# Nine one-hot tables, a gather ring of two tiles, shared zeroing, and the last tile's layers in halves

## The chip, the cores and the metric

The kernel runs on one core of one Trainium2 chip. The metric is the device time of one execution in microseconds (us). Three executions of the kernel before took 116.82, 116.73 and 115.96 us, a median of 116.73 us. The execution that was profiled took 116.79 us; its span, from the first to the last thing that the trace shows, is 114.9 us.

## The reference, cut to what matters

```python
e = jnp.stack([tbl_0[ids[:, 0]], ..., tbl_25[ids[:, 25]]], axis=1)         # 512 x 26 x 128, float32
combined = concatenate((dense[:, None, :], e), axis=1)                      # 27 features of 128 numbers
interactions = einsum('bfd,bgd->bfg', combined, combined)                   # all dot products of a sample
z = concatenate((dense, interactions[:, iu, ju]), axis=1)                   # the 351 pairs above the diagonal
h = concatenate([z, dense], axis=1)                                         # 607 columns
h = maximum(h @ W_top1 + b_top1, 0)                                         # 607 -> 512
h = maximum(h @ W_top2 + b_top2, 0)                                         # 512 -> 256
y = h @ W_top3                                                              # 256 -> 1
```

There are 512 samples. Eight tables have 1000 rows, nine have 1250, eight have 12500 and one has 125000; every row holds 128 floats. The smallest tables need not be gathered: a row of a table can be picked by a matrix product with a one-hot matrix.

## The kernel before, in words

The 512 samples are four tiles of 128. A sample's 27 features are "slots": slot 0 is the dense one, slot s is table s-1. `features_T` holds all features with the 128 numbers on the partitions, 32 places a sample.

**The look-up stage.** `HOT` names eight slots whose tables (1000 rows, eight chunks of 125 rows) are loaded whole. For table h TensorE first spreads the ids over the partitions (`spread_ids`, L587, two matmuls into `dots_ps`), VectorE compares them with row numbers (`one_hot`, L505, seven of the eight chunks in two instructions) and ScalarE makes the last chunk (`one_hot_tail`, L451 and L454). ScalarE rounds the table to the type float32r (`split_table`, L391, `table_hi`), VectorE takes the rest (`low_part`, L515, `table_lo`), and TensorE multiplies both parts with the one-hot chunks (`look_up`, L611, 16 matmuls of 512 columns into `mlp_ps`). ScalarE then moves the 128x512 result into `features_T` (`move_hot`). `onehot` has one set of chunks, `table_hi` and `table_lo` have two. So table h+1 is compared only as table h's chunks are used, and ScalarE splits table h+2 only when table h has been used up.

**The gathers.** The 18 other tables are gathered by GpSimd, one indirect DMA for each table and tile (L383, 72 in all), in five groups a tile. TensorE transposes a group (`turn_group`, L622) and ScalarE moves it (`move_group`).

**The pairs and the layers.** For each tile TensorE computes all dot products, two samples a matmul (`multiply_pairs`, L649: 58 columns of weights, 52 moved columns), in four parts; ScalarE and VectorE copy them into `pairs_T` after the second and the fourth (`spread`, L391 and L283, eight small copies each). The last four slots' blocks of pairs go out to DRAM and back in a packed form (`spread_dram`, L357, and `packed_T`, L363, on SP's queue). Layer 1 sums five chunks, three of pairs, one packed and the dense one (`layer1`, L686, four float32 matmuls of 128 weight columns and 128 moved columns each); layer 2 is eight such matmuls (L700), layer 3 two with one weight column (L709). ScalarE and VectorE apply the ReLUs (L430, L435, L520). In the trace every float32 matmul but a transpose is two MATMUL instructions. The last tile's pairs come in two passes: an early one for the slots above 12 (`EARLY`, L643) and a late one for the rest (`LATE`, L649).

**What sets the order.** Each engine runs in program order. `STEPS`, a list written out by hand, gives the order of all these steps; TensorE walks it, and ScalarE and VectorE walk their share of it. Semaphores tie them. Ahead of the walk VectorE zeroes `pairs_T` (L530), makes constants and `ids_rows` (L540), compares table 0 and zeroes `w1_pairs` and `w1_packed` (L544, L545).

## Time and profile before

| | us |
|---|---|
| median of three executions | 116.73 |
| profiled execution | 116.79 |
| its span | 114.9 |
| look-up stage, to the end of the last table's matmuls | to 52.9 |
| from there to the last copy of the result | 52.9 to 113.3 |
| result out and end | 113.3 to 114.9 |

The page gives for each engine its busy time, and in 40 slices of the span the busy tenths of each. A row of the timeline gives the start, the time from the start of the first to the end of the last instruction that it merges, the engine, the line, what is written and read, and in brackets how long the engine had been idle and who ended that. Matmuls overlap, so what one costs in a stream is the spacing of the starts: of n merged instructions the time less the length of one, divided by n-1.

### The profile page before, as it was taken

To read this page: it belongs to the slowest core of one execution; us is meant where nothing else is said; L and a number is where in the kernel's file an instruction comes from. 1 tells how busy PE (TensorE), PEld (TensorE's weight loads), DVE (VectorE), ACT (ScalarE), POOL (GpSimd) and SP (SyncE) were. 2 spreads that over 40 slices of the span, in tenths; PEclk is the share of its full clock that TensorE was granted. 3 is DMA by queue.
4 is the path that set the end of the run, shared out by engine and by line. 5 is a ranking of instruction groups with operands and counts; after the bars stand their busy time and mean duration, and the time that the engine had idled before them with its cause. 6 is when DMAs were issued, how large, how long until landed. Compare 5 with 4: busy or idle time off the path is not lost.

```text
span 114.9 us, 3014 instructions
## 1 busy us (share of the span) xinstructions
PE 98.6 (86%) x1229; PEld 80.9 (70%) x1229; DVE 70.3 (61%) x133; ACT 75.3 (66%) x155; POOL 70.5 (61%) x79
## 2 busy tenths in 40 slices
PE   0268969899999899997987989899999897999892
PEld 0127747676868476775976968799999675988780
DVE  4779899989999999980454029607280054509121
ACT  7683069599999949796599029937288254829230
POOL 2777777677767776777777677677777760000000
PEclk9999999999999999999999999999999999999999
DMA  2899879998776221121122422233115211210000
GB/s 46 228 229 226 204 161 241 297 286 241 187 222 146 87 65 46 49 71 46 51 63 70 129 72 66 78 113 86 47 46 160 74 50 24 74 39 11 0 6 4
DMA packets 8700, 12.46 MB, mean 108 GB/s; under 512 B 2324, under 2 KB 5900, under 8 KB 8686
## 3 DMA queue, kind: packets, MB, share of 16 engines
q1 hardware_dynamic: 6382, 7.54, 24.6%
q0 software_dynamic: 2304, 4.72, 16.1%
q8 instruction: 10, 0.16, 0.6%
q14 instruction: 4, 0.03, 0.1%
HBM read 11.21 MB, written 1.05 MB: 107 GB/s over the span
## 4 chain that ended last, share of the span: by engine, by line
PE 41%; DVE 15%; issue 12%; ACT 11%; POOL 9%; DMA 7%; another core or an unknown queue 4%; ACTq 0%
PE mlp_ps L686 11%; POOL gathered L383 9%; DVE onehot L505 9%; PE dots_ps L649 8%; PE mlp_ps L611 7%; ACT pairs_T L391 5%; PE mlp_ps L700 5%; DMA gathered<-in_tbl_dram,ids_sb 5%; PE turn_ps L622 4%; ACT features_T L391 3%; PE dots_ps L643 3%; DVE pairs_T L283 3%; DVE table_lo L515 3%; DMA ids_sb<-in_ids_dram 2%
## 5 line engine op out<-in xcount | busy, mean ns | idle before, releaser
L383 POOL DMA_INDIRECT gathered<-in_tbl_dram,ids_sb x72 | 69.7, 967 | 23.3 <-issue 21.6
L283 DVE COPY pairs_T<-dots_ps 26x112 f32<-26x112 f32 (+4 forms) x80 | 19.6, 245 | 29.8 <-PE dots_ps L649 9.2
L505 DVE TENSOR_TENSOR onehot<-dots_ps,row_number 125x2048 fp32r<-125x2048 f32 (+1 forms) x16 | 31.6, 2015 | 1.9 <-PE dots_ps L587 1.4
L391 ACT ACTIVATE pairs_T<-dots_ps 26x112 f32<-26x112 f32 (+4 forms) x80 | 18.7, 234 | 17.5 <-PE dots_ps L649 5.4
L611 PE MATMUL mlp_ps<-onehot,table_hi 125*128 125x512 f32 x64 | 26.3, 432 | 2.5 <-DVE onehot L505 2.5
L611 PE MATMUL mlp_ps<-onehot,table_lo 125*128 125x512 f32 x64 | 24.7, 407 | 0.0
L391 ACT ACTIVATE features_T<-turn_ps 128x512 f32<-128x512 f32 (+1 forms) x21 | 20.7, 1029 | 1.1 <-PE turn_ps L622 1.1
L611 PEld LDWEIGHTS mlp_ps<-onehot,table_hi 125*128 125x128 f32 x64 | 12.9, 204 | 8.4 <-issue 5.4
L649 PE MATMUL dots_ps<-features_T 128*58 128x52 f32 x512 | 16.0, 217 | 1.4 <-issue 1.2
L649 PEld LDWEIGHTS dots_ps<-features_T 128*58 128x58 f32 x512 | 14.6, 133 | 2.9 <-issue 1.7
L611 PEld LDWEIGHTS mlp_ps<-onehot,table_lo 125*128 125x128 f32 x64 | 12.8, 200 | 2.6
L622 PE MATMUL turn_ps<-ident,gathered 128*128 128x128 f32 x72 | 11.4, 278 | 2.8 <-DMA gathered<-in_tbl_dram,ids_sb 2.4
L686 PE MATMUL mlp_ps<-pairs_T,w_pairs 128*128 128x128 f32 x96 | 12.2, 279 | 0.5 <-DVE pairs_T L283 0.4
L686 PEld LDWEIGHTS mlp_ps<-pairs_T,w_pairs 128*128 128x128 f32 x96 | 11.3, 192 | 0.9 <-ACT pairs_T L391 0.6
L622 PEld LDWEIGHTS turn_ps<-ident,gathered 128*128 128x128 f32 x72 | 8.3, 141 | 5.1 <-DMA gathered<-in_tbl_dram,ids_sb 3.9
L587 PE MATMUL dots_ps<-ids_rows,pick 26*125 26x512 f32 x16 | 6.7, 504 | 5.1 <-DVE ids_rows L540 5.1
L451 ACT ACTIVATE onehot<-dots_ps,minus_row 125x512 fp32r<-125x512 f32 x8 | 5.5, 686 | 8.2 <-PE mlp_ps L611 8.2
L515 DVE TENSOR_TENSOR table_lo<-table_sb,table_hi 125x512 fp32r<-125x512 f32 x16 | 10.2, 678 | 0.5 <-ACT table_hi L391 0.5
L391 ACT ACTIVATE table_hi<-table_sb 125x1024 fp32r<-125x1024 f32 x8 | 8.4, 1047 | 2.6 <-DMA table_sb<-in_tbl_dram 2.6
L391 ACT ACTIVATE features_T<-mlp_ps 128x512 f32<-128x512 f32 x8 | 8.9, 1108 | 0.9 <-PE mlp_ps L611 0.9
L520 DVE TENSOR_SCALAR h_T<-mlp_ps,cols_sb 128x128 f32<-128x128 f32 x12 | 3.8, 348 | 8.2 <-PE mlp_ps L686 5.3
L700 PE MATMUL mlp_ps<-h_T,w_sb 128*128 128x128 f32 x64 | 8.1, 279 | 0.3 <-ACT h_T L430 0.3
(38 smaller groups left out, 63.7 us busy)
## 6 DMA issues: line engine op xcount, KB each, us to landing
table_sb<-in_tbl_dram SPq DMA_DIRECT2D x8, 448.0 KB
gathered<-in_tbl_dram,ids_sb POOLq DMA_INDIRECT x72, 3.5
spread_dram<-pairs_T SPq DMA_DIRECT2D x4, 256.0 KB, 2.4
w_sb<-in_W_top_dram SPq DMA_DIRECT2D x1, 512.0 KB, 5.8
table_sb<-in_tbl_dram SPq DMA_DIRECT2D x8, 52.0 KB
dense_sb<-in_r_dense_features_dram SPq DMA_DIRECT2D x1, 256.0 KB, 6.7
w_dense<-in_W_top_dram SPq DMA_DIRECT2D x1, 256.0 KB
w_back<-in_W_top_dram SPq DMA_DIRECT2D x1, 256.0 KB
```

Of the source, the lines that this page charges most:

```text
L283: last = copy(pairs_T[SLOTS * f0:SLOTS * f0 + rows, chunks.start:end, samples], src.rearrange("p b f -> p f b"))
L383: nc.gpsimd.indirect_dma_start(gathered[:, t, place[s], :], None, tables[s - 1], bass.IndirectOffsetOnAxis(ap=ids_sb[:, t, s - 1:s], axis= ...
L391: return nc.scalar.activation(dst, src, ACT.Copy)
L451: nc.scalar.activation(x, ids_ps(1, h), ACT.Abs, bias=minus_row[:, i:i + 1]).then_inc(s_distance, 1)
L505: nc.vector.tensor_tensor(onehot[:, chunks.start:chunks.stop, :], ids_ps(0, h).unsqueeze(1).to_broadcast(shape), row[:, chunks.start:chunk ...
L515: nc.vector.tensor_tensor(table_lo[:, h % SPLIT_BUFS, chunks, :], table_sb[:, h % TABLE_BUFS, chunks, :], table_hi[:, h % SPLIT_BUFS, chun ...
L587: last = nc.tensor.matmul(ids_ps(e, h), pick[:, s:s + 1].to_broadcast([NT, HP]), ids_rows[:, :], start=True, stop=True)
L611: last = nc.tensor.matmul(mlp_ps[:, h % 2, :], part[:, h % SPLIT_BUFS, c, :], onehot[:, c, :], start=(c == 0 and first), stop=(c == n - 1 ...
L622: last = nc.tensor.transpose(turn_ps[:, k % 2, i, :], gathered[:, t, place[s], :], ident[:, :])
L649: last = nc.tensor.matmul(dots_view(p, half)[2 * SLOTS * g:2 * SLOTS * g + rows, place, :, 0:COLS], x.rearrange("p w s -> p (w s)")[:, 1:1 ...
L686: last = nc.tensor.matmul(h1_sum(c), w[:, c * P:(c + 1) * P], x[:, tile_cols(t)], start=first and c % 2 == 0, stop=final, skip_group_check ...
L700: last = nc.tensor.matmul(h2_sum(m), w2_sb[:, c, m * P:(m + 1) * P], h1_T[:, c, t % 2, :], start=(c == 0), stop=(c == C1 - 1))
```

## The change

Slot 4, a table of 1250 rows (ten chunks), joins the one-hot tables as the second of nine; 17 are gathered (68 gathers). `gathered` holds two tiles, so the gathers of tiles 2 and 3 wait until the group that had their place is transposed. `onehot` has two sets. Table 0 is not split: it is multiplied as float32 (`WHOLE`). ScalarE takes over zeroing two of the seven blocks of `pairs_T`, and `w1_packed`, before anything else; it no longer zeroes two groups of the last tile. The last tile's five groups are six. `STEPS` is another list. The late pass moves 24 columns instead of 52. The last tile's layers 1, 2 and 3 run twice, for 64 samples each; the second half has its sums in free banks of `dots_ps`.

```diff
-HOT = [2, 9, 13, 18, 19, 20, 25, 26]
-GROUPS = [(14, 17, 1), (21, 24, 1), (10, 12, 1), (4, 8, 2), (1, 7, 2)]
+WHOLE = 1
+HOT = [2, 4, 9, 13, 18, 19, 20, 25, 26]
+GROUPS = [(14, 17, 1), (21, 24, 1), (10, 12, 1), (6, 8, 2), (1, 7, 2)]
+LAST_GROUPS = GROUPS[:-1] + [(1, 3, 2), (5, 7, 2)]
-TABLE_BUFS, SPLIT_BUFS = 3, 2
+TABLE_BUFS, SPLIT_BUFS, ONEHOT_BUFS = 3, 2, 2
+GATHERED_BUFS = 2
+ZERO_BY_ACT = 5
...
-    compares = [[range(c, min(c + 4, n - 1)) for c in range(0, n - 1, 4)] for n in hot_chunks]
+    compares = [[range(0, n // 2), range(n // 2, n - 1)] for n in hot_chunks]
+    n = hot_chunks[-1]
+    compares[-1] = [range(0, 4), range(4, n - 2), range(n - 2, n - 1)]
...
-        STEPS += layer1(3, "packed", 0, 1, 2) + [("layer2", 3)] + [("layer3", 3)]
+        STEPS += layer1_half(0, 2, 1) + [("layer3", 2)] + layer1_half(0, "packed") + layer1_half(1, 1)
...
+            slots = SLOTS // 2 if p == LATE else SLOTS
+            x = dots_ps[:, (2 * p + half) % 2, 0:PER_QUAD * slots]
...
+        def samples_of(t, *half):
+            return slice(half[0] * P // 2, (half[0] + 1) * P // 2) if half else slice(0, P)
+        def sum_bank(i, t, *half):
+            return dots_ps[:, i, BANK:2 * BANK] if half == (1,) else mlp_ps[:, i, :]
...
+                    if t >= GATHERED_BUFS:
+                        old = t - GATHERED_BUFS
+                        pool.wait_ge(s_turned, turn("group", old, min(g, len(groups_of[old]) - 1)) + 1)
...
-                if h >= SPLIT_BUFS:
+                if h - SPLIT_BUFS >= WHOLE:
                     act.wait_ge(s_onehot_used, chunks_before[h - SPLIT_BUFS + 1])
...
+            zero(pairs_T[:, ZERO_BY_ACT:CHUNKS, :]).then_inc(s_pairs_zeroed, 1)
+            zero(w1_packed[:, :].unsqueeze(1)).then_inc(s_w1_zeroed, 1)
...
+                    if h < WHOLE:
+                        last = nc.tensor.matmul(mlp_ps[:, h % 2, :], table_sb[:, h % TABLE_BUFS, c, :], x.bitcast(F32),
+                                                start=c == 0, stop=c == n - 1)
...
+                        rows, cols = SLOTS + NF - 1, PACK if p == LATE else COLS
```

The start of VectorE, before (L530 to L515; `row_number` is made in between):

```order
L530 MEMSET pairs_T 128x3584
...
L540 CAST ids_rows<-ids_rows_int 26x512 [waits s_ids_rows_int]
L505 TENSOR_TENSOR onehot<-dots_ps,row_number 125x2048 [waits s_ids_spread,s_row_number]
L505 TENSOR_TENSOR onehot<-dots_ps,row_number 125x1536
L515 TENSOR_TENSOR table_lo<-table_sb,table_hi 125x512 [waits s_hi]
L515 TENSOR_TENSOR table_lo<-table_sb,table_hi 125x512
L544 MEMSET w_pairs 128x1536
L545 MEMSET w_packed 124x512
L515 TENSOR_TENSOR table_lo<-table_sb,table_hi 125x512 [waits s_hi]
L515 TENSOR_TENSOR table_lo<-table_sb,table_hi 125x512
L505 TENSOR_TENSOR onehot<-dots_ps,row_number 125x2048 [waits s_onehot_used,s_ids_spread]
```

and after the change:

```order
L565 MEMSET pairs_T 128x2560
...
L575 CAST ids_rows<-ids_rows_int 26x512 [waits s_ids_rows_int]
L576 MEMSET w_pairs 128x1536
L538 TENSOR_TENSOR onehot<-dots_ps,row_number 125x2048 [waits s_ids_spread,s_row_number]
L538 TENSOR_TENSOR onehot<-dots_ps,row_number 125x1536
L538 TENSOR_TENSOR onehot<-dots_ps,row_number 125x2560 [waits s_ids_spread]
L538 TENSOR_TENSOR onehot<-dots_ps,row_number 125x2048
L548 TENSOR_TENSOR table_lo<-table_sb,table_hi 125x640 [waits s_hi]
L548 TENSOR_TENSOR table_lo<-table_sb,table_hi 125x640
L548 TENSOR_TENSOR table_lo<-table_sb,table_hi 125x512 [waits s_hi]
L548 TENSOR_TENSOR table_lo<-table_sb,table_hi 125x512
L538 TENSOR_TENSOR onehot<-dots_ps,row_number 125x2048 [waits s_onehot_used,s_ids_spread]
```

Two tables are compared in a row, the first has no low part, and the zeroing of `w1_pairs` (printed as `w_pairs`) stands ahead of the first compare. From there on both lists repeat two low parts and two compares a table.

TensorE from the first table on, before:

```order
L587 MATMUL dots_ps<-ids_rows,pick 125x512 x2
L569 MATMUL turn_ps<-ident,rows_sb 128x8
L587 MATMUL dots_ps<-ids_rows,pick 125x512 x2
L611 MATMUL mlp_ps<-onehot,table_hi 128x512 x8
L611 MATMUL mlp_ps<-onehot,table_lo 128x512 x8
L622 MATMUL turn_ps<-ident,gathered 128x128 x8
L587 MATMUL dots_ps<-ids_rows,pick 125x512 x2
```

and after:

```order
L622 MATMUL dots_ps<-ids_rows,pick 125x512 x2
L604 MATMUL turn_ps<-ident,rows_sb 128x8
L622 MATMUL dots_ps<-ids_rows,pick 125x512 x2
L646 MATMUL mlp_ps<-onehot,table_sb 128x512 x8
L663 MATMUL turn_ps<-ident,gathered 128x128 x4
L622 MATMUL dots_ps<-ids_rows,pick 125x512 x2
```

Sixteen matmuls in float32r have become eight in float32 that read `table_sb` itself; behind them four transposes stand where there were eight, and then the ids of the third table are spread.

TensorE's end, after the change, from the last of the late parts on (`dots_ps` is the second half's sums here):

```order
L690 MATMUL dots_ps<-features_T 58x2x12 x16
L727 MATMUL dots_ps<-dense_T,w_dense 128x64 x4
...
L727 MATMUL mlp_ps<-packed_T,w_packed 128x64 [waits s_packed_3]
L727 MATMUL mlp_ps<-packed_T,w_packed 128x64 x3
L727 MATMUL dots_ps<-pairs_T,w_pairs 128x64 [waits s_pairs_dve,s_pairs_act]
...
L727 MATMUL dots_ps<-packed_T,w_packed 128x64 [waits s_packed_3]
...
L741 MATMUL mlp_ps<-h_T,w_sb 128x64 [waits s_h1_relu_act]
...
L741 MATMUL dots_ps<-h_T,w_sb 128x64 [waits s_h1_relu_act]
```

The last tile's layer 1 was 20 matmuls of 128 moved columns and is 40 of 64; its layer 2 was 8 and is 16. The weights of each are still 128 columns wide.

## Rows read from the trace of the kernel before

**Rows 1.** The page: busy tenths of TensorE and VectorE, and the clock, in 40 slices.

```profile
PE   0268969899999899997987989899999897999892
...
DVE  4779899989999999980454029607280054509121
...
PEclk9999999999999999999999999999999999999999
```

**Rows 2.** Windows of the two stages: busy us (instructions) by engine, clock, DMA.

```profile
6.50:52.90 46.40, 42.64 (x178) 31.51 (x178) 43.34 (x35) 35.86 (x44) 35.42 (x37) 1.00 0.66 168
52.90:113.40 60.50, 54.60 (x1052) 48.70 (x1049) 23.45 (x92) 35.05 (x109) 31.44 (x34) 1.00 0.22 61
```

**Rows 3.** Timeline of VectorE in the look-up stage; the columns are explained above.

```profile
1.56 3.04 DVE L530 MEMSET pairs_T<- 128x3584 f32 x1 [1.56 <-PEq L744]
...
6.50 3.96 DVE L505 TENSOR_TENSOR onehot<-dots_ps,row_number 125x2048 fp32r<-125x2048 f32 x2 [1.41 <-PE dots_ps L587]
...
41.52 3.95 DVE L505 TENSOR_TENSOR onehot<-dots_ps,row_number 125x2048 fp32r<-125x2048 f32 x2
45.39 1.28 DVE L515 TENSOR_TENSOR table_lo<-table_sb,table_hi 125x512 fp32r<-125x512 f32 x2
46.59 3.95 DVE L505 TENSOR_TENSOR onehot<-dots_ps,row_number 125x2048 fp32r<-125x2048 f32 x2
```

**Rows 4.** Timeline of TensorE in the look-up stage.

```profile
8.94 3.75 PE L611 MATMUL mlp_ps<-onehot,table_hi 125*128 125x512 f32 x8 [1.31 <-DVE onehot L505]
12.49 2.89 PE L611 MATMUL mlp_ps<-onehot,table_lo 125*128 125x512 f32 x8
...
17.31 0.72 PE L587 MATMUL dots_ps<-ids_rows,pick 26*125 26x512 f32 x2
...
18.30 0.39 PE L611 MATMUL mlp_ps<-onehot,table_lo 125*128 125x512 f32 x1
18.52 0.39 PE L611 MATMUL mlp_ps<-onehot,table_hi 125*128 125x512 f32 x1
```

**Rows 5.** The chain that ended last, its step from the last table's matmuls.

```profile
49.02 3.90 PE mlp_ps L611 x16
```

**Rows 6.** Timeline of ScalarE: the second table's split.

```profile
9.92 1.06 ACT L391 ACTIVATE table_hi<-table_sb 125x1024 fp32r<-125x1024 f32 x1 [1.24 <-DMA table_sb<-in_tbl_dram]
```

**Rows 7.** Instruction groups by form: weight loads (PEld) of float32, busy us, mean ns.

```profile
L649 PEld LDWEIGHTS dots_ps<-features_T 128*58 128x58 f32 x512 | 14.6, 133 | 2.9 <-issue 1.7 <-ACT features_T L391 0.4
...
L686 PEld LDWEIGHTS mlp_ps<-pairs_T,w_pairs 128*128 128x128 f32 x96 | 11.3, 192 | 0.9 <-ACT pairs_T L391 0.6 <-issue 0.2
...
L709 PEld LDWEIGHTS turn_ps<-h_T,cols_sb 128*1 128x1 f32 x16 | 1.0, 82 | 0.8 <-DVE h_T L520 0.4
```

**Rows 8.** Timeline of TensorE after the look-up stage.

```profile
54.08 1.92 PE L649 MATMUL dots_ps<-features_T 128*58 128x52 f32 x64 [0.83 <-issue]
...
56.41 1.06 PE L686 MATMUL mlp_ps<-dense_T,w_dense 128*128 128x128 f32 x8
...
61.05 0.66 PE L622 MATMUL turn_ps<-ident,gathered 128*128 128x128 f32 x4 [1.15 <-DMA gathered<-in_tbl_dram,ids_sb]
...
104.84 0.60 PE L709 MATMUL turn_ps<-h_T,cols_sb 128*1 128x128 f32 x4
...
106.96 2.92 PE L686 MATMUL mlp_ps<-pairs_T,w_pairs 128*128 128x128 f32 x24 [0.43 <-DVE pairs_T L283]
```

**Rows 9.** Waits: the early pass's matmuls, us in total, times, longest.

```profile
PE dots_ps L643 <- issue: 1.2, 2, 0.8
```

**Rows 10.** Timeline of SP's queue: a tile's pairs to DRAM and back.

```profile
61.66 0.40 SPq L357 DMA_DIRECT2D spread_dram<-pairs_T  x1
64.34 2.69 SPq L363 DMA_DIRECT2D packed_T<-spread_dram  x4
```

**Rows 11.** Timeline of GpSimd: the first and the last of 72 gathers.

```profile
3.09 1.10 POOL L383 DMA_INDIRECT gathered<-in_tbl_dram,ids_sb  x1 [1.70 <-DMA ids_sb<-in_ids_dram]
...
93.45 0.94 POOL L383 DMA_INDIRECT gathered<-in_tbl_dram,ids_sb  x1 [0.30 <-issue]
```

More of the change, by code:

```diff
@@ L87, in dlrm_tower @@
     assert sorted(HOT + fetched) == list(range(1, NF))
-    assert all(s < PACK for slots in group_slots[EARLY_GROUPS:] for s in slots)
+    assert all(s < PACK for slots in group_slots[LAST][EARLY_GROUPS:] for s in slots)
     with ExitStack() as ctx:
@@ L182, in dlrm_tower @@
         s_out = sem("s_out")
-        N_PADS = 1 + NG - EARLY_GROUPS
         def group(t, g):
@@ L214, in dlrm_tower, with layer1_half @@
-        STEPS += [("layer3", 1)] + group(3, 3) + [("layer2", 2)] + group(3, 4) + layer1(3, "dense")
-        STEPS += part(LATE, 0) + part(LATE, 1) + part(LATE, 2) + part(LATE, 3) + [("layer3", 2)]
-        STEPS += layer1(3, "packed", 0, 1, 2) + [("layer2", 3)] + [("layer3", 3)]
-        chunks_of = [[step[2] for step in STEPS if step[:2] == ("layer1", t)] for t in range(TILES)]
-        assert all(sorted(map(str, x)) == sorted(map(str, [*range(WIDE), "dense", "packed"])) for x in chunks_of)
+        def layer1_half(half, *chunks):
+            return [("layer1", LAST, q, half) for q in chunks]
@@ L224, in dlrm_tower @@
+        PARTS_OF = [(t,) for t in range(LAST)] + [(LAST, 0), (LAST, 1)]
+        chunks_of = {part: [step[2] for step in STEPS if step[0] == "layer1" and (step[1], *step[3:]) == part]
+                     for part in PARTS_OF}
+        assert all(sorted(map(str, x)) == sorted(map(str, [*range(WIDE), "dense", "packed"])) for x in chunks_of.values())
         TURNS = [step for step in STEPS if step[0] in ("rows", "dense", "group", "layer3")]
@@ L593, in look_up @@
                     spread_ids(h + 1)
[L595 removed]
+                if h < WHOLE:
+                    pe.wait_ge(s_table[h], 32)
+                else:
+                    pe.wait_ge(s_hi, h - WHOLE + 1)
                 if h >= 2:
                     pe.wait_ge(s_hot_moved, h - 1)
[L600 to L614 removed]
@@ L685, in layer1 @@
                         w, x = w1_pairs[:, q, :], pairs_T[:, q, :]
-                    last = nc.tensor.matmul(h1_sum(c), w[:, c * P:(c + 1) * P], x[:, tile_cols(t)],
+                    last = nc.tensor.matmul(h1_sum(c, t, *half), w[:, c * P:(c + 1) * P], x[:, columns(t, *half)],
                                             start=first and c % 2 == 0, stop=final, skip_group_check=True)
```

247 lines of the change are left out of this document (130 added, 117 removed).

## The prediction, made before the changed kernel ran

> **What bounds the kernel now.** I read the page's slices first, then the windows of the two stages, the timelines of VectorE and TensorE in the look-up stage, TensorE's timeline behind it with its idle brackets, and at last the weight loads by form.
>
> The slices show two kernels in one [rows 1]. Up to 52.9 us VectorE's tenths are nearly all 9. After that TensorE's are, and VectorE is often idle. The windows say it in numbers [rows 2]: from 6.5 to 52.9 VectorE is busy 43.34 of 46.4 us, from 52.9 to 113.4 TensorE is busy 54.60 of 60.5 us. In the look-up stage a table costs VectorE two compares and two low parts, and the starts repeat every 5.07 us (46.59 less 41.52) [rows 3]: 3.87 us of compares (45.39 less 41.52) and 1.20 us of low parts. TensorE needs 3.65 us for a table's 16 matmuls (0.23 apart), 0.65 for the ids before them and 0.1 for each transpose, some 4.8 us [rows 4], so it keeps up. The stage ends 3.9 us after the first compare of the last table [rows 5]. Behind it each microsecond of TensorE work is on the path, less what idle time can be filled.
>
> **The look-up stage, step by step.** VectorE's first memset shrinks from 3584 to 2560 elements, which gives 0.87 us (two sevenths of 3.04) [rows 3]. The memset of `w1_pairs` now runs while TensorE spreads the ids, a wait of 1.41 us. So the first compare starts at 5.7 us, not 6.5. The cost of the zeroing on ScalarE is nothing: it adds about 1.7 us (by 3.04 us for 3584 elements) behind its first zeroing, and its first work that others need, the second table's split, starts at 9.92 only because of the DMA [rows 6]. If that cover were gone, at most those 1.7 us would be late. The larger second table, a quarter more bytes, lands perhaps 1 us later; its low part is not due before 14.5.
>
> VectorE then compares table 0 to 9.6 us and the ten-chunk table to 14.5 (nine chunks for seven, 4.97 us), and its low parts (a quarter larger) and the third table's take it to 17.2. Here it must wait, for two reasons that the order rows show.
>
> First, the third table's ids are spread only behind the float32 table 0 on TensorE. No row has a float32 matmul of 512 columns. The lower bound is the float32r price, 0.23 us each warm (a table's 16 in 3.9 us [rows 5]). The nearest row is float32 with a single weight column: four instructions in 0.60 us, spacing 0.11 us for 128 columns [rows 8], two instructions a matmul, so 0.87 us for 512 columns. I take that, as the type is the same. The start of TensorE is slower still: the first table's low parts, eight in 2.89 us, begin 0.43 us apart and would take 3.4 us at that pace, so the last are as close as later ones, 0.23 [rows 4]. The profile's clock row prints full speed throughout [rows 1], but the spacings are those of 1.2 and of 2.4 GHz. The change comes near 14.4 us, 5.4 us after TensorE's unbroken work began at 8.94. After the change unbroken work begins at 7.9, when the first compare is done, so I put the switch at 12.5 to 13.3. Then three of the eight matmuls cost 1.74 us, five 0.87, and table 0 ends at 17.1, with four transposes and the ids at 18.2. VectorE waits 1.1 us.
>
> Second, `table_hi` still has two buffers. The fourth table's split waits until the ten-chunk table is used up: 20 matmuls at 0.23 us from 18.3, so 22.9; split 1.05 us, 24.1. VectorE has been idle since its compare ended at 22.2: 1.9 us. The second one-hot set does not help there. From 24.1 the 5.07 us cycle runs undisturbed: its split comes an iteration early and TensorE's 4.8 us fit. The ninth table's low part starts at 24.1 + 5 x 5.07 = 49.4, its first compare ends at 52.8, and 3.9 us later, at **56.7**, the stage ends. It ended at 52.9: **3.8 us later**. The bounds are 53.7 (no waits, the float32r price) and 58 (slow clock to the end of table 0).
>
> **The stage behind it.** The moved columns of the last tile's layers are halved, the weights are not. Layer 1 goes from 40 to 80 instructions, layer 2 from 16 to 32. What does one with 128 weight columns and 64 moved ones cost? At 128 and 128 the spacing is 0.112 us (eight in 1.06 us) [rows 8]. With one weight column and 128 moved it is 0.109. So both the weights and the moved columns could set it. The pairs tell them apart: 58 weight columns, 52 moved, 64 instructions that go in pairs in 1.92 us, 53 ns a pair. That is 0.48 of 112; the weights' share is 0.45, the moved columns' 0.41. The weight loads themselves take 82, 133 and 192 ns for 1, 58 and 128 columns [rows 7], 0.87 ns a column above a fixed part, 110 ns for 128. They overlap a matmul before them only as far as that lasts. So I take 0.112 us for 64 moved columns, the upper bound; the lower is half, 0.055. The half-width layers add 56 instructions at 0.112: **6.3 us**. The late pass keeps its 58 weight columns and its time, though it moves 24 columns for 52.
>
> By the Trainium skill, page "TensorE: Matmul & The Clock Gate", section "LDWEIGHTS (loading the stationary operand)", a weight load takes P / 1.2 ns by its columns P, 107 ns for 128; the trace's 110 agrees, and by that figure the estimate for the layers would be 6.0 us. The same page's section "Back-to-back issue gap" gives N / 2.4 + 2.5 ns for N moved columns, 29 ns for 64; float32 here costs twice its figure for 128, so the estimate by it is 58 ns and almost nothing for the layers.
>
> What is saved: three transposes of the 43 behind the look-up (0.3 us), and idle time. TensorE is idle for 5.9 of the stage's 60.5 us [rows 2]. The largest pieces that I see are 1.15 us for a gather, 0.43 for the last copies and 0.83 at the start [rows 8], and 1.2 us put down to issue in the early pass [rows 9]. The new list has work in place of all but three: at the start 0.5 us stays, because ScalarE's move of the last table is still waited for; the 1.2 us stay; and 0.3 us I leave for the last ReLUs. So **3.9 us** go. Late next would be the gathers, the packed pairs and the copies. The gathers, 1.25 us apart [rows 11], end four earlier, at 88.5, and the order wants none before it lands. The ring never waits: tile 2's first gather is the 35th, at 45.5, and its place is read near 18; tile 3's is the 52nd, at 66.7, its place read before 45. The way to DRAM and back takes 5.4 us to the last issue and 0.8 to its landing [rows 10]: the first tile's comes 0.35 us late at most, the last one's just as it is due. The late pass's copies, the last thing before layer 1's last chunks now, lie beside matmuls of the other half.
>
> Sum of this stage: + 6.3 - 0.3 - 3.9 = + 2.1. Both stages: 3.8 + 2.1 = **+ 5.9 us** on the profiled 116.79, so 122.7; the median of the runs lies 0.06 under that execution, which gives **122.6 us**. A measurement of this kernel tells about 1% from no change.
>
> **The rivals.**
>
> *The price goes by moved columns (faster).* If an instruction with 64 moved columns costs 55 ns, the layers add nothing, 6.3 us less; and the late pass, two halves of 1.8 us [rows 8], falls by half, 1.8 less. That gives 114.5 us. It decides: with the late pass scaling alike, the kernel is 1% faster once the 64-column spacing is under about 63 ns. For it: float32r matmuls of 512 columns do go by columns. Against it: the pairs' 53 ns, where moved columns alone would leave 45. By the skill's rule on gaps this would happen. Chance 0.18.
>
> *VectorE doesn't wait in the look-up stage.* If the clock is up early and the float32 matmuls are cheaper, the stage ends at 53.7: 119.6 us. Against it is the buffer of `table_hi`, which is there at any clock. Chance 0.10.
>
> *More stops than I see.* TensorE's program grows, and the gaps put down to issue [rows 9] may come more often; ScalarE's queue may delay a move. 125.5 us. Chance 0.10.
>
> *Both savings at once*, or an order so much better that other losses vanish: 111.5 us. Chance 0.03.
>
> **The numbers.** My forecast has 0.59, at 120 to 125 us. The range of 8 in 10 leaves out most of the first rival and of the last: 116.5 to 125.5. Faster by over 1%: 0.16 of the first rival and 0.03, 0.19. Within 1%: 0.02 of the first and 0.07 where half of each saving comes true, 0.09. Slower: 0.72.
>
> **What would show it.** In the changed kernel's timeline: the first compare at 5.7; table 0's float32 instructions 0.43 us apart once the clock is up; VectorE idle before the third table's compare and the fourth's low part; the look-up stage's end at 56.7; eight 64-column instructions in 1.06 us, not 0.6; the half pass of the late pairs in 1.8 us, not 1; no gather waited for. I am wrong if the 64-column spacing is near 55 ns, or if the look-up stage ends before 54.

## The result, and the profile after

The changed kernel takes **123.41 us**, the median of four executions (123.18 to 124.08), beside 116.78 us for the kernel before in the same comparison (115.96 to 117.53, four executions). The ratio is 1.058, with a 95% interval of 1.050 to 1.066: it is slower by about 6%. The prediction was 122.6 us, in a range of 116.5 to 125.5. Some executions of every kernel run some per cent slower at a lower granted clock; the medians here are of all executions, the ratios leave those out. The execution that was profiled took 123.18 us, and its span is 121.2 us, 6.3 more than before.

The page of the changed kernel, first its busy times, then slices of the span, as in [rows 1]; one slice is 3.0 us here:

```profile
PE 110.7 (91%) x1307; PEld 89.4 (74%) x1307; DVE 74.7 (62%) x139; ACT 76.6 (63%) x163; POOL 68.6 (57%) x76
...
PE   0379999999999999699899999998799999999993
...
DVE  5999968499999978997068703670280556430120
...
PEclk9999999999999999999999999999999999999999
...
GB/s 54 194 257 243 115 4 262 270 272 283 234 218 206 195 93 83 56 53 58 43 69 50 139 82 43 80 120 83 46 55 123 26 5 92 23 6 0 0 0 1
```

VectorE's row has three dents in the look-up stage (6, 8 and 4 in the sixth to eighth slice, which hold two waits, 7 and 8 in the 15th and 16th) that [rows 1] hasn't. The DMA row says something about them: in the sixth slice it moved 4 GB/s, with tables still to be loaded. TensorE's row is fuller than before, up to its end.

A window of the changed kernel; each engine's busy us (instructions), in the order PE, PEld, DVE, ACT, POOL, then the clock, the DMA share and GB/s. It goes from the end of the look-up stage, which is the end of the last table's last matmul (shown below it), to the end of the last copy of the result, as the 52.9 to 113.3 of the kernel before:

```profile
58.57:119.59 61.02, 58.94 (x1109) 54.22 (x1106) 24.02 (x95) 35.29 (x114) 24.88 (x27) 1.00 0.20 53
```

```profile
58.18 0.39 PE L653 MATMUL mlp_ps<-onehot,table_lo 125*128 125x512 f32 x1
```

The look-up stage now ends at 58.57 instead of 52.92: **5.7 us later**. The second stage takes 61.02 us instead of the 60.41 that it took from 52.92 to 113.33: **0.6 us more**. TensorE has 4.4 us more to do in it (58.94 for 54.59) and is idle 3.7 us less (2.08 for 5.82).

VectorE's timeline in the look-up stage:

```profile
5.63 8.81 DVE L538 TENSOR_TENSOR onehot<-dots_ps,row_number 125x2048 fp32r<-125x2048 f32 x4
14.36 2.74 DVE L548 TENSOR_TENSOR table_lo<-table_sb,table_hi 125x640 fp32r<-125x640 f32 x4
18.51 3.96 DVE L538 TENSOR_TENSOR onehot<-dots_ps,row_number 125x2048 fp32r<-125x2048 f32 x2 [1.41 <-issue]
24.34 1.29 DVE L548 TENSOR_TENSOR table_lo<-table_sb,table_hi 125x512 fp32r<-125x512 f32 x2 [1.87 <-ACT table_hi L430]
...
45.95 1.29 DVE L548 TENSOR_TENSOR table_lo<-table_sb,table_hi 125x512 fp32r<-125x512 f32 x2 [1.25 <-ACT table_hi L430]
```

Three brackets are the three dents. The first two are the ones that the prediction named (the first is put down to issue, but the third table's ids are spread until 18.42, and the compare starts behind them). The third stands 21.6 us behind the second, where it saw an undisturbed cycle.

TensorE's timeline at the start, and what ended its largest idle times behind the look-up stage:

```profile
7.99 9.34 PE L646 MATMUL mlp_ps<-onehot,table_sb 125*128 125x512 f32 x16
17.16 0.60 PE L663 MATMUL turn_ps<-ident,gathered 128*128 128x128 f32 x4
17.70 0.72 PE L622 MATMUL dots_ps<-ids_rows,pick 26*125 26x512 f32 x2
...
59.75 3.62 PE L690 MATMUL dots_ps<-features_T 128*58 128x52 f32 x128 [0.51 <-issue]
...
85.45 1.16 PE L727 MATMUL mlp_ps<-packed_T,w_packed 124*128 124x128 f32 x8 [0.98 <-DMA packed_T<-spread_dram]
```

Table 0's sixteen float32 instructions hold TensorE for 9.2 us, and the third table's ids come right behind the four transposes. No gather is waited for, but one is only just in time. The chain that ended last goes through it: it landed at 72.26, and the transposes started at 72.31, right behind the matmuls ahead of them. The last row of the three is the landing of the packed pairs that TensorE then waited for at 85.45:

```profile
69.19 3.07 DMA gathered<-in_tbl_dram,ids_sb
72.31 0.66 PE turn_ps L663 x4
...
83.13 2.28 DMA packed_T<-spread_dram
```

The third dent, followed back through ScalarE's timeline, the chain of waits and SP's queue:

```profile
44.85 1.06 ACT L430 ACTIVATE table_hi<-table_sb 125x1024 fp32r<-125x1024 f32 x1 [2.17 <-DMA table_sb<-in_tbl_dram]
```

```profile
31.08 13.74 DMA table_sb<-in_tbl_dram
```

```profile
17.36 0.31 SPq L355 DMA_DIRECT2D table_sb<-in_tbl_dram  x1
```

and the same load in SP's queue of the kernel before:

```profile
11.68 0.31 SPq L319 DMA_DIRECT2D table_sb<-in_tbl_dram  x1
```

ScalarE was idle until the eighth table landed, 13.74 us after its load was issued. The row at 17.36 shows where the DMA lost its lead: SP issued three tables by 5.69 and then nothing until 17.36, because the fourth table takes table 0's place in `table_sb`, and table 0 is read by the slow float32 matmuls to the end. In the kernel before the last reader of table 0 was VectorE's low part, and the place was free at 11.68. So the DMA had nothing to move near 16 us, and from there on it worked at 218 to 283 GB/s for six slices, weight loads among the tables.

### The profile page after: what moved, and what is told of

It is laid out like the page before. It is cut to its first block, busy times and chain, and to the rows that moved or that the text cites. A ratio compares the mean times of both kernels' runs of the same rounds, so it can differ in the third digit from the quotient of the medians.

```text
span 121.2 us, 3188 instructions
## 1 busy us (share of the span) xinstructions
PE 110.7 (91%) x1307; PEld 89.4 (74%) x1307; DVE 74.7 (62%) x139; ACT 76.6 (63%) x163; POOL 68.6 (57%) x76
## 4 chain that ended last, share of the span: by engine, by line
PE 51%; DMA 21%; POOL 9%; DVE 5%; issue 5%; SPq 4%; ACT 3%; DVEq 0%
DMA table_sb<-in_tbl_dram 11%; PE mlp_ps L727 10%; POOL gathered L422 9%; PE mlp_ps L646 8%; PE mlp_ps L649 6%; PE mlp_ps L653 5%; PE dots_ps L690 5%; PE dots_ps L727 4%; PE mlp_ps L741 3%; DMA spread_dram<-pairs_T 3%; DMA rows_sb<-in_W_top_dram 3%; DMA gathered<-in_tbl_dram,ids_sb 3%; PE dots_ps L622 2%; PE dots_ps L684 2%; PE turn_ps L663 2%
## 5 line engine op out<-in xcount | busy, mean ns | idle before, releaser
L422 POOL DMA_INDIRECT gathered<-in_tbl_dram,ids_sb x68 | 67.8, 997 | 22.2 <-issue 20.1
L538 DVE TENSOR_TENSOR onehot<-dots_ps,row_number 125x2048 fp32r<-125x2048 f32 (+4 forms) x19 | 36.5, 1970 | 1.4 <-issue 1.4
L430 ACT ACTIVATE features_T<-turn_ps 128x512 f32<-128x512 f32 (+2 forms) x22 | 19.7, 952 | 5.8 <-PE turn_ps L663 5.1
L649 PEld LDWEIGHTS mlp_ps<-onehot,table_hi 125*128 125x128 f32 x66 | 12.4, 188 | 6.5 <-issue 3.4
L690 PE MATMUL dots_ps<-features_T 128*58 128x52 f32 (+1 forms) x512 | 15.5, 216 | 0.6 <-issue 0.5
L690 PEld LDWEIGHTS dots_ps<-features_T 128*58 128x58 f32 x512 | 14.4, 133 | 2.1 <-issue 1.8
L553 DVE TENSOR_SCALAR h_T<-mlp_ps,cols_sb 128x128 f32<-128x128 f32 (+1 forms) x12 | 3.6, 331 | 19.4 <-PE mlp_ps L727 16.3
L430 ACT ACTIVATE table_hi<-table_sb 125x1024 fp32r<-125x1024 f32 (+1 forms) x8 | 8.7, 1083 | 9.4 <-DMA table_sb<-in_tbl_dram 4.8
L653 PEld LDWEIGHTS mlp_ps<-onehot,table_lo 125*128 125x128 f32 x66 | 12.4, 188 | 2.4
L727 PE MATMUL mlp_ps<-pairs_T,w_pairs 128*128 128x128 f32 (+1 forms) x96 | 12.9, 280 | 0.0
L548 DVE TENSOR_TENSOR table_lo<-table_sb,table_hi 125x512 fp32r<-125x512 f32 (+1 forms) x16 | 10.5, 699 | 3.1 <-ACT table_hi L430 3.1
L646 PE MATMUL mlp_ps<-onehot,table_sb 125*128 125x512 f32 x16 | 9.3, 750 | 0.1
L741 PE MATMUL mlp_ps<-h_T,w_sb 128*128 128x128 f32 (+1 forms) x64 | 8.1, 280 | 0.0
```

What stands on the lines that cost most here:

```text
L422: nc.gpsimd.indirect_dma_start(gathered[:, t % GATHERED_BUFS, place[s], :], None, tables[s - 1], bass.IndirectOffsetOnAxis(ap=ids_sb[:, t, ...
L430: return nc.scalar.activation(dst, src, ACT.Copy)
L538: nc.vector.tensor_tensor(onehot[:, h % ONEHOT_BUFS, chunks.start:chunks.stop, :], ids_ps(0, h).unsqueeze(1).to_broadcast(shape), row[:, c ...
L548: nc.vector.tensor_tensor(table_lo[:, h % SPLIT_BUFS, chunks, :], table_sb[:, h % TABLE_BUFS, chunks, :], table_hi[:, h % SPLIT_BUFS, chun ...
L646: last = nc.tensor.matmul(mlp_ps[:, h % 2, :], table_sb[:, h % TABLE_BUFS, c, :], x.bitcast(F32), start=c == 0, stop=c == n - 1)
L649: nc.tensor.matmul(mlp_ps[:, h % 2, :], table_hi[:, h % SPLIT_BUFS, c, :], x, start=c == 0, stop=False)
```

## Experiments

Each run is told beside the kernel before on the same chip. "Once" stands for the last tile's layers run once for 128 samples, "split" for table 0 split in float32r like the others.

### The last tile's layers once

```diff
-        STEPS += part(LATE, 1) + part(LATE, 2) + [("layer2", 2)] + part(LATE, 3) + layer1_half(1, "dense")
-        STEPS += layer1_half(0, 2, 1) + [("layer3", 2)] + layer1_half(0, "packed") + layer1_half(1, 1)
-        STEPS += layer1_half(0, 0) + layer1_half(1, 2) + layer1_half(0, "dense") + layer1_half(1, "packed", 0)
-        STEPS += [("layer2", 3, 0)] + [("layer2", 3, 1)] + [("layer3", 3, 0)] + [("layer3", 3, 1)]
+        STEPS += part(LATE, 1) + part(LATE, 2) + [("layer2", 2)] + part(LATE, 3) + layer1(3, "dense")
+        STEPS += [("layer3", 2)] + layer1(3, "packed", 0, 1, 2) + [("layer2", 3)] + [("layer3", 3)]
...
```

> The changed kernel with the last tile's layers 1, 2 and 3 run once for 128 samples, in the order of the kernel before at that place; all else as in the change. Theory (a float32 matmul with 128 weight columns costs 0.112 us an instruction however few columns it moves): TensorE has 56 instructions less, 6.3 us, of which about 1 us comes back as the last ReLUs that the other half no longer covers: 5.3 us faster than the changed kernel, about 118.1 us, still 1% over the kernel before. Rival (the price goes by moved columns and the 6 us were lost elsewhere): nothing is saved and the uncovered ReLUs cost 1 us: 124.4 us.

It took 117.88 us, a ratio of 1.010 (1.004 to 1.016) to before: 5.5 us under the changed kernel. The end of TensorE's timeline, first of the changed kernel, then of this one:

```profile
99.68 2.75 PE L690 MATMUL dots_ps<-features_T 128*58 128x24 f32 x96
...
114.95 1.95 PE L741 MATMUL mlp_ps<-h_T,w_sb 128*128 128x64 f32 x16
116.74 1.95 PE L741 MATMUL dots_ps<-h_T,w_sb 128*128 128x64 f32 x16
```

```profile
108.16 2.84 PE L725 MATMUL mlp_ps<-pairs_T,w_pairs 128*128 128x128 f32 x24
111.28 2.05 PE L739 MATMUL mlp_ps<-h_T,w_sb 128*128 128x128 f32 x16 [0.27 <-ACT h_T L463]
```

Layer 2 takes 1.95 us for 64 samples and 2.05 for 128, so the second half is paid in full. What the halves were to hide, the wait for the last ReLU, is 0.27 us.

### Half the moved columns in the kernel before

```diff
-                    last = nc.tensor.matmul(h1_sum(c), w[:, c * P:(c + 1) * P], x[:, tile_cols(t)],
+                    cols = slice(t * P, t * P + P // 2) if t == LAST else tile_cols(t)
+                    last = nc.tensor.matmul(h1_sum(c)[:, 0:P // 2] if t == LAST else h1_sum(c), w[:, c * P:(c + 1) * P], x[:, cols],
```

and the same in layer 2: half of the last tile's results are left out.

> The kernel before, but the last tile's layers 1 and 2 move only 64 of their 128 columns, so half of that tile's results are left out; the number of instructions is unchanged. Theory (weight load sets the spacing): spacing stays 0.112 us and the time is that of the kernel before within 0.3 us, 116.7 us. Rival (moved columns set it): 56 instructions at 0.057 us less, 3.2 us faster, 113.6 us.

It took 117.05 us (ten executions) beside 116.79, a ratio of 1.000 (0.994 to 1.006). TensorE's timeline of this kernel:

```profile
107.15 2.86 PE L687 MATMUL mlp_ps<-pairs_T,w_pairs 128*128 128x64 f32 x24 [0.49 <-DVE pairs_T L283]
110.28 2.00 PE L702 MATMUL mlp_ps<-h_T,w_sb 128*128 128x64 f32 x16 [0.27 <-ACT h_T L430]
```

24 instructions go in 2.86 us, where 128 moved columns took 2.92 [rows 8]. By moved columns it would have been near half. So the weight load sets the spacing, and the first rival falls.

### Table 0 split again

```diff
-WHOLE = 1
+WHOLE = 0
...
+                    split_table(0)
...
+            low_part(0)
```

> The changed kernel with table 0 split into two float32r parts again, like the other eight tables. Theory (the look-up stage is late because the float32 matmuls of table 0 hold TensorE until 17.3 us and hold table 0's buffer, so that the fourth table's load is issued at 17.4 us and VectorE waits three times, 1.41, 1.87 and 1.25 us): these waits go, 1.28 us of low parts come back, and the stage ends 3 us earlier, at 55.3 instead of 58.4; 120.2 us. Rival (the waits come from the third buffer pair of the split tables and from the ninth table's traffic, whatever table 0's type): only the first wait goes and the low parts take its place, 123.3 us.

It took 121.67 us, a ratio of 1.041 (1.033 to 1.049): 1.7 us less than the changed kernel, between the two expectations. VectorE's timeline has one wait left behind its first compare:

```profile
12.28 1.56 DVE L549 TENSOR_TENSOR table_lo<-table_sb,table_hi 125x640 fp32r<-125x640 f32 x2 [0.62 <-ACT table_hi L430]
```

All three dents are gone: the float32 table made the first, had its part in the second, and made the third by way of SP. What the expected 3 us left out is this wait for the ten-chunk table's landing. It is 0.62 us here, where the ids landed 0.8 us late and hid the rest of it, and 1.42 us in the kernel after next, whose ids were in time; both kernels have these low parts at 12.2 to 12.3.

### Weight loads ahead of the fourth table

```diff
-            load_table(3)
-            load_table(4)
             sp.dma_start(w1_dense[:, :], w_top1[0:D, :]).then_inc(s_w1_ends, 16)
             sp.dma_start(w1_back[:, :], w_top1[D + PAIRS:2 * D + PAIRS, :]).then_inc(s_w1_ends, 16)
-            load_table(5)
             sp.dma_start(w2_sb[:, :, :], w_top2.rearrange("(c p) n -> p c n", p=P)).then_inc(s_w2, 16)
+            load_table(3)
+            load_table(4)
+            load_table(5)
```

> The changed kernel with three weight loads (1 MB in all) issued ahead of the fourth table's load instead of behind the fifth's and the sixth's. Theory (the third wait of VectorE, 1.25 us for a table that landed 14 us after its issue, is the backlog of a DMA that had nothing to do from 12.5 to 17.4 us while SP waited for table 0's buffer): the idle stretch is filled, the table lands in time, 1.25 us less, 122.2 us. Rival (the late table lies behind the eight small weight loads issued just before it): it is as late as before, 123.4 us.

It took 122.32 us, a ratio of 1.050 (1.044 to 1.056): 1.1 us less. VectorE's and ScalarE's timelines of this kernel:

```profile
44.50 1.28 DVE L548 TENSOR_TENSOR table_lo<-table_sb,table_hi 125x512 fp32r<-125x512 f32 x2
```

```profile
43.03 1.06 ACT L430 ACTIVATE table_hi<-table_sb 125x1024 fp32r<-125x1024 f32 x1 [0.43 <-PE mlp_ps L653]
```

The weights now load while SP waits for table 0's place, the eighth table is there in time, the third wait has no bracket any more, and the other two stay. The third wait was the late landing. The look-up stage ended 1.5 us earlier here (the next instruction starts at 56.91 for 58.41), the execution 0.9 us earlier (122.24 for 123.18): TensorE's wait for the packed pairs grew from 0.98 to 1.3 us.

### Both undone: once and split

> Both undone at once: the last tile's layers for 128 samples, and table 0 in two float32r parts. Theory (the two lie in different stages, one after the other): the savings add, 5.5 us and 1.7 us off the changed kernel, 116.2 us, the kernel before within 1%. Rival (the earlier end of the look-up stage is eaten by the gathers, which end at the same time): nothing is added to the first, 117.9 us.

The edits are the first and the third together. It took 115.85 us (ten executions, 115.17 to 116.33) beside 116.20, a ratio of 0.997 (0.993 to 1.001). VectorE's and TensorE's timelines:

```profile
12.21 1.56 DVE L547 TENSOR_TENSOR table_lo<-table_sb,table_hi 125x640 fp32r<-125x640 f32 x2 [1.42 <-ACT table_hi L428]
```

```profile
70.65 0.66 PE L663 MATMUL turn_ps<-ident,gathered 128*128 128x128 f32 x4 [0.40 <-DMA gathered<-in_tbl_dram,ids_sb]
...
83.05 1.16 PE L727 MATMUL mlp_ps<-packed_T,w_packed 124*128 124x128 f32 x8 [0.54 <-DMA packed_T<-spread_dram]
```

Beside the kernel before, the changed kernel was 6.6 us slower and this one is 0.35 faster: the two edits together take 7.0 us off, where apart they took 5.5 and 1.7. The rest of the change (the ninth table, the ring, the order, the shared zeroing) pays for itself and no more.

### One one-hot set

The kernel of the last run with `ONEHOT_BUFS` 1 instead of 2.

> As whole_split0, but with one set of one-hot chunks. Theory (VectorE's own 5.07 us a table is the bound and the second set relieves a wait that was short in the kernel before, under 0.3 us a table at the start): 0.5 to 1 us slower than whole_split0. Rival (the second set is what lets VectorE run without a stop): over 2 us slower.

It took 117.24 us, a ratio of 1.009 (1.005 to 1.013), 1.4 us more than with two sets, between the two expectations. The largest wait that comes back is at the ten-chunk table's compare, in VectorE's timeline:

```profile
14.36 5.02 DVE L537 TENSOR_TENSOR onehot<-dots_ps,row_number 125x2560 fp32r<-125x2560 f32 x2 [1.22 <-PE mlp_ps L653]
```

With two sets this compare started at 13.69, 0.67 us earlier, because the wait for the table's landing ahead of it was longer there (1.42 for 0.68). The rest comes in small waits of at most 0.25 us in later cycles: the look-up stage ended 1.7 us later than with two sets (58.11 for 56.44).

### Eight tables and 18 gathered, and the last tile's groups later

```diff
-HOT = [2, 4, 9, 13, 18, 19, 20, 25, 26]
-GROUPS = [(14, 17, 1), (21, 24, 1), (10, 12, 1), (6, 8, 2), (1, 7, 2)]
+HOT = [2, 9, 13, 18, 19, 20, 25, 26]
+GROUPS = [(14, 17, 1), (21, 24, 1), (10, 12, 1), (4, 8, 2), (1, 7, 2)]
...
-        STEPS += [("hot", 8)] + group(1, 3) + group(1, 4) + part(0, 0) + part(0, 1) + part(0, 2) + part(0, 3)
+        STEPS += group(1, 3) + group(1, 4) + part(0, 0) + part(0, 1) + part(0, 2) + part(0, 3)
```

> As whole_split0, but with eight tables looked up and 18 gathered, the order of steps otherwise the same. Theory (the ninth table costs VectorE one table's time, 6.3 us, and saves four gathers, 5.0 us): the look-up stage ends 6.3 us earlier, but the last tile's gathers end at 93.5 us and the transposes of its last groups, which stand 38 us behind the look-up stage, now wait some 5 us for them: 115.5 us, at most 1 us better than whole_split0. Rival (the gathers are never waited for, TensorE and VectorE alone bound it): 6 us better, 110 us.

I was wrong: 119.27 us, a ratio of 1.028 (1.019 to 1.037). TensorE's timeline, and windows around its longest wait:

```profile
61.73 0.66 PE L663 MATMUL turn_ps<-ident,gathered 128*128 128x128 f32 x4 [2.54 <-DMA gathered<-in_tbl_dram,ids_sb]
...
73.62 0.97 PE L663 MATMUL turn_ps<-ident,gathered 128*128 128x128 f32 x4 [3.47 <-DMA gathered<-in_tbl_dram,ids_sb]
74.38 1.91 PE L727 MATMUL mlp_ps<-packed_T,w_packed 124*128 124x128 f32 x8
```

```profile
70.00:74.00 4.00, 0.53 (x5) 0.39 (x4) 0.00 (x0) 0.13 (x1) 3.08 (x4) 0.98 0.18 49
74.00:78.00 4.00, 4.00 (x59) 3.77 (x59) 0.82 (x3) 1.69 (x4) 3.09 (x4) 0.60 0.24 64
```

The look-up stage ended 6 us earlier than with nine tables, at 50.3, but GpSimd did not: 7.0 us of waits for gathers in three pieces, at tile 2's groups and not, as I had it, at the last tile's. Behind the 3.47 us of idle time the granted clock of the next stretch was 0.60, a mean of the two levels, and eight packed matmuls took 1.91 us instead of 1.16.

The other kernel of this pair also puts the last tile's fourth to sixth group (`group(3, 3)` to `group(3, 5)`) behind the early pass.

> As eight, but the last three groups of the last tile are transposed later, behind the early pass and around layer 2 of the third tile, just ahead of the late pass. Theory (the last gather lands near 96.3 us and what must follow it, the late pass, its copies and the last layers, takes 15 us): the wait of eight shrinks to 1 or 2 us, 113.4 us, 3% under the kernel before. Rival (work put ahead of the groups was no wait before, so nothing is gained): as eight.

It missed as well, and so did its rival: 123.05 us (120.1 to 125.44), too scattered for a ratio, 3.8 us more than eight. The waits stand where they stood, since they were never the last tile's; the third row is in the early pass:

```profile
62.34 1.06 PE L663 MATMUL turn_ps<-ident,gathered 128*128 128x128 f32 x4 [3.22 <-DMA gathered<-in_tbl_dram,ids_sb]
...
74.05 0.66 PE L663 MATMUL turn_ps<-ident,gathered 128*128 128x128 f32 x4 [2.92 <-DMA gathered<-in_tbl_dram,ids_sb]
...
95.39 0.29 PE L684 MATMUL dots_ps<-features_T 128*14 128x14 f32 x17 [0.79 <-issue]
```

From 90 to 110 us TensorE was idle for 3.2 us, where it was never idle with the groups at their old place: 1.2 us are put down to issue in the early pass, 1.4 us are waits for ScalarE around the groups that were moved (0.73 and 0.69), and the rest was not traced.

So in this order of steps the ninth table is worth 3.4 us (119.27 less 115.85). It costs VectorE 6 us, and it takes four gathers of 1.25 us, 5.0 us, off GpSimd. But the order was written for nine tables: the kernel before has eight and an order of its own, and takes 116.20 us on this chip, 0.35 more than nine.

### The ten-chunk table third

Once and split, with `HOT = [2, 9, 4, ...]`.

> As whole_split0, but the ten-chunk table is looked up third instead of second. Theory (VectorE's one wait left in the look-up stage, 1.42 us ahead of the second table's low parts, is that table's landing, which its quarter more bytes make late): the wait shrinks to 0.2 us, 1.2 us less, 114.6 us. Rival (VectorE's earlier start only moves the wait to the third table, or the gathers of the third tile, waited for 0.4 us, take it all): 115.6 us or more.

It took 116.67 us (ten executions), a ratio of 1.000 (0.995 to 1.005): nothing gained. Its profiled execution took 118.62 us, so only the start of VectorE's timeline is read from it:

```profile
18.15 1.56 DVE L547 TENSOR_TENSOR table_lo<-table_sb,table_hi 125x640 fp32r<-125x640 f32 x2 [2.38 <-ACT table_hi L428]
```

The wait of 1.42 us for the landing was traded for one of 2.38 on the second buffer of `table_hi`, six microseconds later.

### Compares from SBUF

```diff
-                    nc.vector.tensor_tensor(onehot[:, h % ONEHOT_BUFS, chunks.start:chunks.stop, :],
...
+                copy(ids_f[:, h % 2, :], ids_ps(0, h)).then_inc(s_ids_copied, 1)
...
+                    nc.vector.tensor_scalar(onehot_all[:, onehot_at(h) + c, :], ids_f[:, h % 2, :],
+                                            row[:, c:c + 1], None, ALU.is_equal).then_inc(s_onehot, 1)
```

Once and split, with the ten-chunk table third; VectorE also makes the last chunk, which ScalarE made, and TensorE spreads the ids once for a table instead of twice.

> As ten_later, with VectorE's compares made another way: the spread ids are copied from PSUM to SBUF once a table, each of a table's eight chunks is one compare with a scalar for each partition, ScalarE makes no chunk, and TensorE spreads the ids once instead of twice. Theory (VectorE's pace bounds the look-up stage, and a compare of 512 elements out of SBUF costs about 0.33 us where one out of PSUM costs 0.55; the Trainium skill, page 'VectorE: DVE Perf Modes', lets float32 tensor_scalar run at twice the pace out of SBUF): a table costs VectorE some 4.5 us instead of 5.07, the stage ends about 5 us earlier, and then tile 2's gathers are waited for about 4 us: 113.5 us. Rival (no faster out of SBUF: 0.55 us a chunk, eight chunks, 6.2 us a table): the stage ends 10 us later, 125 us.

It took 126.03 us, a ratio of 1.085 (1.076 to 1.094): the rival's number, but not its mechanism. VectorE's timeline, GpSimd's timeline, the group of GpSimd's gathers, and the same group of the changed kernel:

```profile
23.31 0.68 DVE L540 COPY ids_f<-dots_ps 125x512 f32<-125x512 f32 x1
...
25.11 3.25 DVE L535 TENSOR_SCALAR onehot_all<-ids_f,row_number 125x512 fp32r<-125x512 f32 x8
28.28 0.68 DVE L540 COPY ids_f<-dots_ps 125x512 f32<-125x512 f32 x1
```

```profile
26.41 2.07 POOL L423 DMA_INDIRECT gathered<-in_tbl_dram,ids_sb  x1 [0.30 <-issue]
28.79 0.94 POOL L423 DMA_INDIRECT gathered<-in_tbl_dram,ids_sb  x1 [0.30 <-issue]
```

```profile
L423 POOL DMA_INDIRECT gathered<-in_tbl_dram,ids_sb x68 | 76.0, 1117 | 22.2 <-issue 20.1 <-DMA ids_sb<-in_ids_dram 1.7 <-PE turn_ps L746 0.3
```

```profile
L422 POOL DMA_INDIRECT gathered<-in_tbl_dram,ids_sb x68 | 67.8, 997 | 22.2 <-issue 20.1 <-DMA ids_sb<-in_ids_dram 1.7 <-PE turn_ps L663 0.3
```

A chunk costs 0.40 us (3.17 for eight) instead of 0.55 (3.87 for seven). The eighth chunk and the copy of the ids eat that up: the cycle is 4.97 us (28.28 less 23.31) instead of 5.07, where the theory had 4.5 and the rival 6.2. The look-up stage did not end 10 us later, as the rival had it, but 1.7 us earlier than with once and split alone (the next instruction starts at 54.70 for 56.44). By the Trainium skill, page "VectorE: DVE Perf Modes", section "The perf-mode tier table (the rule you actually need)", `tensor_scalar` on float32 in SBUF runs two elements a cycle; the rows go that way. What it cost was elsewhere: a gather's mean rose to 1117 ns, and TensorE waited 9.0 us for gathers in four pieces. The gathers are slow only while these compares run: one beside them took up to 2.07 us, one beside the low parts 0.94, and from 54.94 on, behind the look-up stage, they take 0.94 again. Between 4 and 52 us GpSimd worked on 31 gathers, where with once and split alone it worked on 38, and seven gathers of 1.25 us are most of the 9.0 us. No run has these compares without the copies of the ids or the other way about, so which part of the edit does it was not isolated.

### The DMA to the ten-chunk table alone

```diff
-            sp.dma_start(dense_sb[:, :, :], dense.rearrange("(t p) d -> p t d", p=P)).then_inc(s_dense, 16)
+            sp.wait_ge(s_table[1], 32)
             load_table(2)
             load_table(3)
             load_table(4)
+            sp.dma_start(dense_sb[:, :, :], dense.rearrange("(t p) d -> p t d", p=P)).then_inc(s_dense, 16)
```

> This is the kernel that splits table 0 and has the last tile's layers once (115.85 us), and SP now gives the ten-chunk table the DMA to itself: the third table's load waits until it has landed, and the dense features' load goes behind the fifth table's (they are not due before 31 us). There the ten-chunk table's split waited for its landing until 10.91 and VectorE 1.42 us for the split. Theory A (the gathers are the next floor): the table lands about 1 us earlier, the wait falls to 0 to 0.4, the fourth table's split, which waits for TensorE, gives 0.3 back, and the look-up stage ends 0.7 to 1.1 earlier, near 55.5. But tile 2's gather was already waited for by 0.40 us near 70.6, GpSimd issues on its own schedule, and so that wait grows to 1.1 to 1.5 us: the end hardly moves, 115.5 to 115.9 us. Theory B (VectorE's chain alone sets it, as in a kernel whose gathers are all in time): the gain lasts to the end, 114.8 us. Theory C: the DMA is shared otherwise than I read, the ten-chunk table lands as before, nothing changes in the look-up stage, 115.9 us with the 1.42 us wait still there.

It took 115.74 us (12 executions) beside 116.21, a ratio of 0.995 (0.991 to 1.000), half a per cent under the kernel before, at the edge of what the interval tells. The kernel without this edit had 115.85 us on another chip, a ratio of 0.997 (0.993 to 1.001): the two are not told apart, as theory A expected. VectorE's timeline and TensorE's:

```profile
11.46 1.56 DVE L548 TENSOR_TENSOR table_lo<-table_sb,table_hi 125x640 fp32r<-125x640 f32 x2 [0.66 <-ACT table_hi L429]
```

```profile
55.65 0.82 PE L664 MATMUL turn_ps<-ident,gathered 128*128 128x128 f32 x6
...
70.20 0.66 PE L664 MATMUL turn_ps<-ident,gathered 128*128 128x128 f32 x4 [0.74 <-DMA gathered<-in_tbl_dram,ids_sb]
...
83.09 1.16 PE L728 MATMUL mlp_ps<-packed_T,w_packed 124*128 124x128 f32 x8 [1.03 <-DMA packed_T<-spread_dram]
```

The table landed earlier, VectorE's wait fell by 0.76 us, and the look-up stage ended 0.79 us earlier (55.65 for 56.44). The wait for the gather took 0.34 of it, the wait for the packed pairs 0.49. The packed matmuls start at 83.09, as at 83.05 without the edit. Under this order GpSimd and the way to DRAM and back take what the look-up stage gives.

## Why the prediction was right, and where it was not

**The halves** were the largest term, + 6.3 us, and it held. The spacing of an instruction with 64 moved columns is 0.112 us (16 from 114.95 to 116.74), undoing the halves gave 5.5 us back, and halving the moved columns alone gave nothing. In the profiled executions the second stage is 5.7 us shorter without the halves, and the look-up stage, which the edit does not touch, happened to end 0.6 us later (59.00 for 58.41). Of the 0.6 between 5.7 and 6.3, 0.27 is the wait for the last ReLU, which comes back; the other 0.3 was not traced. By the Trainium skill, page "TensorE: Matmul & The Clock Gate", section "LDWEIGHTS (loading the stationary operand)", loading 128 weight columns takes some 107 ns; the spacing of 112 is near it. The rule of the same page of the Trainium skill, section "Back-to-back issue gap", for the gap of an isolated matmul, N / 2.4 + 2.5 ns, gives 29 ns, or an estimate of 58 for the two instructions of float32; this stream's 112 is far from it.

**The late pass** was said to keep its time: 96 instructions with 24 columns took 2.75 us, 128 with 52 columns take 3.62 in the same kernel (at 59.75), 0.027 each in both. So the moved columns do not set the pace, and what both have in common is the 58 weight columns.

**The start** came near what was worked out: first compare at 5.63 (said 5.7), table 0's float32 instructions 0.85 us apart up to 12.4 and 0.43 after, although the clock row prints full speed throughout; the next work at 17.16 (said 17.1). Here two slips met. Three slow matmuls and five fast ones from 7.9 on are 5.2 and 4.35 us, which is 17.5 and not 17.1; but the faster level came at 12.4, before the range of 12.5 to 13.3, and only five instructions were slow instead of six. The first wait was 1.41 us (said 1.1), the second 1.87 (said 1.9), the low part behind it at 24.34 (said 24.1). ScalarE's zeroing cost nothing, as said: it took 1.6 us (the 3.04 us for 3584 elements give 1.3 and not 1.7), and the second table's split waited for the DMA all the same, until 10.16.

**The undisturbed cycle failed.** The prediction had the look-up stage end at 56.7, at most at 58, and it ended at 58.57. Of the 1.9 us, 1.25 are the third wait. I had costed each edit on VectorE and TensorE, and had read of SP's queue only that the larger second table lands later. I did not ask when table 0's place in `table_sb` comes free, with TensorE as its last reader: the fourth load went out at 17.36, 5.7 us later than before. The run with the weight loads ahead of it settles this. Of the rest, 0.2 us is the late low part at 24.34, 0.1 lies in the cycles, and some 0.2 is the step from the end of the last table's first compare to its matmuls, which the kernel before had too and the sum left out. The upper bound of 58 doesn't follow from its own condition: by the same steps, the slow spacing to the end of table 0 gives about 61.

**The second stage's sum failed in size**, + 0.6 for + 2.1. The idle time that went is 3.7 us, near the prediction's 3.9, but other pieces in part, which is luck. The gaps put down to issue in the early pass [rows 9], which were to stay, are gone; the wait for the second tile's packed pairs, 0.98 us, came in. The prediction had looked at the first and the last tile's, with 0.8 us from the last issue to the landing; here it was 2.28. And the early pass's busy time fell, which no step had. The groups by form of that pass, before and after (busy us, mean ns of one, and after the second bar the idle time before them):

```profile
L643 PE MATMUL dots_ps<-features_T 128*14 128x14 f32 x256 | 3.7, 177 | 1.5 <-issue 1.2
```

```profile
L684 PE MATMUL dots_ps<-features_T 128*14 128x14 f32 x256 | 2.9, 177 | 0.0
```

It is the same 256 instructions: 64 of them now take 0.69 us in three of the four parts and 0.83 in the third, where they were pushed together or held up before. The other pairs, with 512 instructions, fell from 16.0 to 15.5 us. So TensorE's work grew by 4.4 us where the prediction had 6.0. Why the issue gaps went is not settled. Two of the four early parts stood next to each other (128 instructions in 2.04 us) and now all have other work between them, but that can't be the whole of it: in the kernel with the last tile's groups later all four parts have other work between them too, and 1.2 us of issue gaps are there again.

**The sum** came near because two misses go against each other: the look-up stage cost 1.9 us more, the second stage 1.5 less. That is 6.3 on the span for the 5.9 predicted. That they nearly cancel is luck.

**The ring** never made a gather late, and no gather was waited for. But that was so because the look-up stage ended late, and by a hair at 72.26: in the faster kernels of the experiments the gathers are the next thing waited for.

## What to carry to other kernels

Halving a matmul's moved columns is free only while the moved columns set the spacing; where the weights are 128 wide and float32, twice the instructions is twice the time, and a wait of 0.3 us isn't worth 6. A slower reader holds its buffer longer, so follow the buffer to the queue that fills it and to the engine that waits for the filling, even 27 us later. When two engines work towards one third, a microsecond won on the first is handed to the wait for the second: look for the wait next in line before costing a gain to the end.

## What the runs showed of the hardware

- A float32 matmul instruction with 512 moved columns (128 weight columns) had a spacing of 0.43 us at the full clock and 0.85 at half, two instructions a matmul, against 0.23 for one in float32r. Splitting a table in two float32r parts (0.46 us a chunk) costs TensorE half of what one float32 product does (0.86).
- The page's clock row printed full speed for the first slices before and after the change, though the spacings were twice the later ones, those of 1.2 GHz, until 14.4 us before and 12.4 after. The trace's own record of the clock starts there, with full speed at 14.38 us before and at 12.49 after; the row prints full speed for the time ahead of it too. Spacings show the level where the row doesn't.
- In the kernel with eight tables the granted clock was 0.60 in the 4 us behind a wait of 3.47 us, a mean of the two levels; the packed matmuls there were 0.21 us apart, at full speed 0.11. In the profiled execution of the changed kernel, whose longest wait behind the look-up stage is 0.98 us, it stayed at 1.00.
- With VectorE's compares reading SBUF in single-chunk `tensor_scalar` instructions, GpSimd's gathers took 1117 ns on average instead of 965 to 997 in the other kernels, up to 2.07 us beside the compares and 0.94 us once these were over. The copies of the ids belong to the same edit, so the compares alone were not isolated.
